# K's last head copied by three engines in 1, 1 and 2 parts, with rewritten first chunks and a split last sum, in a pre-norm window attention

**Profile.** The page is one execution under the profiler, slowest core; times in us unless marked ns, Lnnn a source line. Parts: engine busy times, 40 slices in busy tenths (PEclk is TensorE's granted clock), DMA queues, the critical chain, the costliest instruction groups (busy, mean ns, idle before and its releaser), DMA issues.

```text
span 107.2 us, 3815 instructions
## 1 busy us (share of the span) xinstructions
PE 94.5 (88%) x1402; PEld 76.7 (72%) x1402; DVE 84.8 (79%) x244; ACT 76.5 (71%) x155; POOL 41.9 (39%) x127
## 2 busy tenths in 40 slices
PE   5956997599999899999999999999999999997760
PEld 5840736568888788887878787888888886776650
DVE  6771477698989798998989898989898987688870
ACT  6943778669695959595959595959595959998210
POOL 6635057352332425251516160607070706414330
PEclk9995799999999999999999999999999999999999
DMA  2625001322251525152245134253240223400024
GB/s 73 191 64 171 0 0 44 111 76 83 53 170 50 145 85 178 44 165 62 77 145 154 58 104 130 68 160 83 65 129 21 73 73 76 147 0 9 0 84 136
DMA packets 7622, 9.53 MB, mean 89 GB/s; under 512 B 1619, under 2 KB 7604, under 8 KB 7604
## 3 DMA queue, kind: packets, MB, share of 16 engines
q1 hardware_dynamic: 7604, 9.29, 29.3%
HBM read 3.30 MB, written 3.15 MB: 60 GB/s over the span
## 4 chain that ended last, share of the span: by engine, by line
PE 52%; DVE 5%; issue 5%; ACT 2%; POOL 1%; DVEq 0%; ACTq 0%
PE ps_y L835 10%; PE ps_s L804 10%; PE ps_q L774 9%; PE ps_ok L823 8%; PE ps_v L784 7%; PE ps_x L744 4%; PE ps_ok L766 3%; PE ps_x L844 2%; DVE row_max L597 1%; DVE shifted L606 1%; DVE o_t L636 1%; PE ps_y L755 1%; ACT k_bd L440 1%; ACT k_bd L430 1%; POOL k_bd L350 1%
## 5 line engine op out<-in xcount | busy, mean ns | idle before, releaser
L784 PEld LDWEIGHTS ps_v<-w_qkv_sb,xn_t 128*128 128x128 f32 x128 | 16.7, 192 | 7.3 <-issue 7.2
L475 ACT ACTIVATE expd<-shifted 128x384 f32<-128x384 f32 (+1 forms) x17 | 8.5, 503 | 16.4 <-DVE shifted L606 16.4
L766 PE MATMUL ps_ok<-xn_t,w_qkv_sb 128*32 128x512 f32 x32 | 17.5, 631 | 1.0 <-ACT xn_t L410 1.0
L823 PE MATMUL ps_ok<-v_bd,exp_t 128*32 128x132 f32 x384 | 17.7, 277 | 0.7 <-DVE exp_t L617 0.7
L774 PE MATMUL ps_q<-xn_t,w_qkv_sb 128*128 128x512 f32 x32 | 18.0, 643 | 0.0
L804 PE MATMUL ps_s<-k_bd,q_t 128*32 128x96 f32 x496 | 13.6, 248 | 4.7 <-POOL k_bd L350 2.2
L325 POOL TENSOR_TENSOR mean_sq<-group_stats 96x2 f32<-96x2 f32 x15 | 3.6, 241 | 36.0 <-DVE group_stats L590 35.9
L410 ACT ACTIVATE xn_t<-ps_x,shift,rstd 96x256 f32<-96x256 f32 x32 | 16.2, 555 | 2.0 <-POOL shift L318 1.6
L784 PE MATMUL ps_v<-w_qkv_sb,xn_t 128*128 128x128 f32 x128 | 17.0, 276 | 0.0
L835 PE MATMUL ps_y<-w_m_sb,o_t 128*128 128x96 f32 x120 | 16.5, 280 | 0.2 <-DVE o_t L636 0.2
L576 DVE BATCH_NORM_STATS2 chan_parts<-ps_x 96x6 f32<-96x256 f32 x32 | 12.1, 419 | 5.0 <-PE ps_x L744 3.8
(11 more groups left out here) (64 smaller groups left out, 138.4 us busy)
## 6 DMA issues: line engine op xcount, KB each, us to landing
x_in<-in_x_dram SPq DMA_DIRECT2D x16, 192.0 KB, 2.5
out_dram<-y_out SPq DMA_DIRECT2D x15, 192.0 KB, 2.1
v_bd<-v_sb SPq DMA_DIRECT2D x56, 49.5 KB, 2.0
out_dram<-y_out SPq DMA_DIRECT2D x2, 96.0 KB, 2.2
pair_rel<-in_L_conv_rel_table_dram SPq DMA_DIRECT2D x8, 1.2 KB
w_qkv_sb<-in_L_conv_Wqkv_dram SPq DMA_DIRECT2D x1, 108.0 KB
w_m_sb<-in_L_conv_Wm_dram SPq DMA_DIRECT2D x1, 36.0 KB
w_qkv_sb<-in_L_conv_bqkv_dram SPq DMA_DIRECT2D x1, 1.1 KB
```

What stands on the lines that cost most here:

```text
L766: nc.tensor.matmul(ps_k1, w_qkv_sb[:, C + D:C + 2 * D], xn_t[:, par, :], start=True, stop=True, tile_position=(0, C)).then_inc(k1_done, 1)
L784: last = nc.tensor.matmul(ps_v[:, b, :], xn_t[:, par, b * P:(b + 1) * P], w_qkv_sb[:, 2 * C - D:3 * C], start=True, stop=True)
L823: last = nc.tensor.matmul(ps_o[h * D:(h + 1) * D, b, :, :], exp_t[:, par, b, h, :], v_bd[:, par, :, b, h, :], start=True, stop=True, tile_ ...
```

**Timings so far.**

| | us |
|---|---|
| median of 3 runs | 108.01 (107.94 to 109.68) |
| the profiled execution's own time | 109.02 |
| its span in the profile | 107.2 |
| TensorE busy | 94.5 (88%) |
| VectorE busy | 84.8 (79%) |
| ScalarE busy | 76.5 (71%) |
| GpSimd busy | 41.9 (39%) |
| mean granted TensorE clock | 0.984 |

**Computes.**

```python
def _L0_conv_ref(x, Wqkv, bqkv, Wm, bm, rel_table):      # x: (32 images, 16 groups, 16 tokens, 96)
    q, k, v = jnp.split(x @ Wqkv + bqkv, 3, axis=-1)     # 3 heads of 32 channels
    q = q.reshape(B, G, P, H, DH) * SCALE
    k = k.reshape(B, G, P, H, DH)
    v = v.reshape(B, G, P, H, DH)
    attn = jnp.einsum('bgihd,bgjhd->bghij', q, k)
    bias = rel_table[REL_IDX].reshape(P, P, H).transpose(2, 0, 1)
    attn = jax.nn.softmax(attn + bias[None, None], axis=-1)
    out = jnp.einsum('bghij,bgjhd->bgihd', attn, v).reshape(B, G, P, D)
    return out @ Wm + bm
...
def _gn(v, G=32, eps=1e-05):                             # 32 groups of 3 channels, over one image
    ...
x = x + _L0_conv_ref(_gn(x), Wqkv, bqkv, Wm, bm, rel_table)   # x: (32, 16, 16, 96) float32
```

**Patch.** K's last head: of its four pieces, ScalarE copies j = 3, VectorE j = 2 and GpSimd j = 0 and 1, where ScalarE copied 2 and 3 and GpSimd 0 and 1. From chunk 5 on, GpSimd makes these copies for chunk c - 1 between the inverse root and the shift of chunk c, where they stood behind the shift. The bias is spread over `k_bd` by two DMAs instead of two VectorE copies. The second chunk's variance moves to VectorE. The first five chunks' orders are new on each engine (five written out instead of four on TensorE and VectorE), K's second head of chunk 0 is formed image by image, TensorE has three more dummy products, and the memset of `o_t`'s ones comes earlier. In the last chunk the second half's output product goes to two banks by columns, its sum is two operations, and the normalisations and transposes of the two parts are interleaved.

```diff
--- before.py
+++ after.py
@@ -127,6 +127,7 @@
         x_banks = [bank.rearrange("p b t -> p (b t)") for bank in ps_x]
         s_ps = [bank[:, 0:NB * H * PAIR].rearrange("p (g k) -> p g k", k=PAIR) for bank in (ps_s, x_banks[0])]
         y_ps = [bank[:, 0:NB * C] for bank in (ps_y, x_banks[1])]
+        y_half = (y_ps[1], ps_s)
 
         weights_loaded = sem("weights_loaded")
         out_weights_loaded = sem("out_weights_loaded")
@@ -143,7 +144,7 @@
         eye_ready = sem("eye_ready")
         bias_copied = sem("bias_copied")
         masked_ready = sem("masked_ready")
-        bias_ready = sem("bias_ready")
+        bias_spread = [sem(f"bias_spread{i}") for i in range(2)]
         xt_done = sem("xt_done")
         parts_ready = sem("parts_ready")
         sq_ready = sem("sq_ready")
@@ -153,6 +154,7 @@
         rstd_steps = sem("rstd_steps")
         pool_waited = sem("pool_waited")
         norm_ready = sem("norm_ready")
+        first_image = sem("first_image")
         xn_ready = sem("xn_ready")
         q_done = sem("q_done")
         k1_done = sem("k1_done")
@@ -162,6 +164,7 @@
         k2_t_ready = sem("k2_t_ready")
         k2_act = sem("k2_act")
         k2_pool = sem("k2_pool")
+        k2_dve = sem("k2_dve")
         v_copied = sem("v_copied")
         v_act = sem("v_act")
         v_pool = sem("v_pool")
@@ -181,7 +184,6 @@
         y_pool = sem("y_pool")
 
         ON_POOL = (LAST - 2, LAST - 1)
-        WARM = 2
 
         def n(c):
 
@@ -192,6 +194,12 @@
             if c == LAST:
                 return [(0, 0, NB // 2), (1, NB // 2, NB)]
             return [(0, 0, NB)]
+
+        def columns(half):
+
+            if half == 0:
+                return [(0, NB * C)]
+            return [(0, NB * C // 2), (NB * C // 2, NB * C)]
 
         def uses(c, slots):
 
@@ -228,7 +236,7 @@
 
             def store_half(half):
                 rows = slice(half * P // 2, (half + 1) * P // 2)
-                sp.wait_ge(y_ready, LAST - len(ON_POOL) + 1 + half)
+                sp.wait_ge(y_ready, LAST - len(ON_POOL) + 1 + 2 * half)
                 sp.dma_start(out_dram[LAST][rows, :], y_out[rows, LAST % 2, :]).then_inc(y_stored[LAST % 2], 16)
 
             def load_pair_rel():
@@ -243,6 +251,14 @@
                         src = bass.AP(tensor=rel.tensor, offset=rel.offset + col * H, ap=[[REL * H, GRID], [1, run]])
                         sp.dma_start(dst, src).then_inc(rel_loaded, 16)
 
+            def spread_bias(par):
+
+                first = k_bd[C:P, 1, 0:1, :, :].rearrange("q n h k -> q n (h k)")
+                rest = k_bd[C:P, par, par:PAIRS, :, :]
+                sp.wait_ge(bias_copied, 1)
+                sp.dma_start(rest.rearrange("q n h k -> q n (h k)"),
+                             first.broadcast_to([PAIR, PAIRS - par, H * PAIR])).then_inc(bias_spread[par], 16)
+
             def spread_v(c):
                 par = c % 2
                 if c == 0:
@@ -262,12 +278,14 @@
             load(1)
             sp.wait_ge(dve_consts, 3)
             sp.dma_start(w_qkv_sb[C:C + 1, :], b_qkv.rearrange("(a n) -> a n", a=1)).then_inc(weights_loaded, 16)
+            load_pair_rel()
             load(2)
-            load_pair_rel()
             sp.dma_start(w_m_sb[0:C, :], w_m).then_inc(out_weights_loaded, 16)
             sp.dma_start(w_m_sb[C:C + 1, :], b_m.rearrange("(a n) -> a n", a=1)).then_inc(out_weights_loaded, 16)
             load(3)
             load(4)
+            spread_bias(0)
+            spread_bias(1)
             for c in range(CHUNKS):
                 if X_AHEAD + 2 <= c + X_AHEAD + 2 < CHUNKS:
                     load(c + X_AHEAD + 2)
@@ -310,15 +328,7 @@
                 nc.gpsimd.memset(o_t[C:P, :, :], 1.0).then_inc(ones_ready, 1)
                 pool.wait_ge(ones_ready, 1)
 
-            def norm_first():
-
-                pool.wait_ge(rstd_steps, 3)
-                nc.gpsimd.tensor_tensor(rstd[:, 0, :], var_eps[:, :], mhalf_t[:, :], ALU.pow).then_inc(rstd_steps, 1)
-                pool.wait_ge(rstd_steps, 4)
-                nc.gpsimd.tensor_tensor(shift[:, 0, :], group_stats[:, 0, :], rstd[:, 0, :], ALU.mult).then_inc(norm_ready, 1)
-
-            def norm(c):
-                par = c % 2
+            def variances(c):
                 neg_mean = group_stats[:, 0, :]
 
                 pool.wait_ge(group_copied, n(c))
@@ -328,12 +338,20 @@
                 pool.wait_ge(rstd_steps, 4 * c + 2)
                 pool.sem_inc(pool_waited, 1)
                 nc.gpsimd.tensor_scalar(var_eps[:, :], var[:, :], 0.0, EPS, ALU.max, ALU.add).then_inc(rstd_steps, 1)
+
+            def inverse_root(c):
+                par = c % 2
+
                 if c >= 2:
                     pool.wait_ge(xn_ready, n(c - 2))
                 pool.wait_ge(rstd_steps, 4 * c + 3)
                 nc.gpsimd.tensor_tensor(rstd[:, par, :], var_eps[:, :], mhalf_t[:, :], ALU.pow).then_inc(rstd_steps, 1)
+
+            def mean_shift(c):
+                par = c % 2
+
                 pool.wait_ge(rstd_steps, 4 * c + 4)
-                nc.gpsimd.tensor_tensor(shift[:, par, :], neg_mean, rstd[:, par, :], ALU.mult).then_inc(norm_ready, 1)
+                nc.gpsimd.tensor_tensor(shift[:, par, :], group_stats[:, 0, :], rstd[:, par, :], ALU.mult).then_inc(norm_ready, 1)
 
             def copy_k2(c):
                 par = c % 2
@@ -343,7 +361,10 @@
                     pool.wait_ge(act_zeroed, 1)
                 if c == 1:
                     pool.wait_ge(act_zeroed, 3)
-                pool.wait_ge(norm_ready, min(n(c + 1), CHUNKS))
+                if c + 1 < 5:
+                    pool.wait_ge(norm_ready, n(c + 1))
+                elif c < LAST:
+                    pool.wait_ge(rstd_steps, 4 * (c + 1) + 4)
                 if c >= 2:
                     pool.wait_ge(s_done, n(c - 2))
                 for j in range(PPB // 2):
@@ -369,15 +390,19 @@
 
             make_constants()
             clear_v_slot()
-            norm_first()
-            norm(1)
-            copy_k2(0)
-            norm(2)
             ones_under_o()
-            copy_k2(1)
-            for c in range(3, CHUNKS):
-                norm(c)
-                copy_k2(c - 1)
+            inverse_root(0)
+            mean_shift(0)
+            for c in range(1, CHUNKS):
+                if c >= 2:
+                    variances(c)
+                inverse_root(c)
+                if c < 5:
+                    mean_shift(c)
+                    copy_k2(c - 1)
+                else:
+                    copy_k2(c - 1)
+                    mean_shift(c)
             copy_v_end(LAST - 1)
             copy_k2(LAST)
             copy_v_end(LAST)
@@ -409,6 +434,8 @@
                     dst = xn_t[0:C, par, i * IMG:(i + 1) * IMG].rearrange("c (n b p) -> c n b p", n=pairs, b=NB)
                     last = nc.scalar.activation(dst, src, ACT.Identity, bias=shift[:, par, i:i + 1],
                                                 scale=rstd[:, par, i:i + 1])
+                    if c == 0 and i == 0:
+                        last.then_inc(first_image, 1)
                 last.then_inc(xn_ready, 1)
 
             def copy_k1(c):
@@ -436,9 +463,8 @@
                 act.wait_ge(k2_t_ready, n(c))
                 if c >= 2:
                     act.wait_ge(s_done, n(c - 2))
-                for j in range(PPB // 2, PPB):
-                    last = nc.scalar.copy(k_bd[2 * D:C, par, j::PPB, 2, :], k2_t[j * PAIR:(j + 1) * PAIR, par, :, :])
-                last.then_inc(k2_act, 1)
+                j = PPB - 1
+                nc.scalar.copy(k_bd[2 * D:C, par, j::PPB, 2, :], k2_t[j * PAIR:(j + 1) * PAIR, par, :, :]).then_inc(k2_act, 1)
 
             def copy_v(c):
                 par = c % 2
@@ -482,22 +508,29 @@
             normalised_x(0)
             copy_k1(0)
             normalised_x(1)
+            copy_v(0)
             copy_k0_q(0)
             copy_k2(0)
-            copy_v(0)
-
+
+            normalised_x(2)
+            copy_k1(1)
+            copy_v(1)
+            exponentials(0)
             copy_k0_q(1)
-            copy_k1(1)
-            exponentials(0)
             copy_k2(1)
-            normalised_x(2)
-            copy_v(1)
-
+
+            copy_k1(2)
+            copy_k2(2)
+            normalised_x(3)
+            copy_k0_q(2)
             exponentials(1)
-            copy_k1(2)
-            copy_k0_q(2)
-
-            for c in range(3, CHUNKS):
+            copy_v(2)
+
+            exponentials(2)
+            copy_k1(3)
+            copy_k0_q(3)
+
+            for c in range(4, CHUNKS):
                 copy_k2(c - 1)
                 normalised_x(c)
                 if copied_at_end(c - 1):
@@ -538,24 +571,14 @@
                     last = nc.vector.tensor_copy(first[:, :, :, w, :], src)
                 last.then_inc(bias_copied, 1)
 
-            def spread_bias(par):
-
-                table = k_bd[C:P, :, :, :, :].rearrange("q s n h k -> q s n (h k)")
-                if par == 0:
```

(145 more changed lines are left out.)

**Outcome.** Change in run time: +1.1%.

| | before | after |
|---|---|---|
| median | 108.05 us | 109.15 us (109.10 to 110.09, 7 runs) |
| ratio to before | | 1.0113 (95% interval 1.0083 to 1.0142) |
| profiled execution, its span | 109.02, 107.2 | 110.09, 108.4 |
| TensorE, VectorE, ScalarE, GpSimd busy | 94.5, 84.8, 76.5, 41.9 | 98.1, 88.0, 71.8, 40.8 |

The change made the kernel 1.1% slower. Both profiles show executions about 1 us longer than the median of their kernel, before because the granted clock falls to half for some 3.5 us from about 8.5 us on (mean clock 0.984), after because of a slow start told of at the end, so times are compared by medians, and traces by stretches of the loop.

A forecast was written before the change was run, and what follows sets the result against it. The prediction saw TensorE working nearly without a break from the fifth chunk on, in a period of about 5.5 us. It summed 108.0 - 0.9 (start) - 0.5 (end) + 0.8 (loop) = 107.4 us, range 105.2 to 109.4.

The forecast's parts named there:

- The loop's step: Loop: with GpSimd's copies ahead of its shift, normalising starts 0.2 us later; 0.07 us more in each of 11 chunks, 0.8 lost.
- the rival by which VectorE's copy would hold up GpSimd's: Loop: VectorE's copy delays GpSimd's two by 0.3 us in each of 11 periods, 110.5 us; slower by over 2%: 0.09.
- The start's 0.9 us: First chunks: less VectorE work, transpose and V's product ahead of scores, first product after one image; 0.9 us gained.
- the 1.85 us hole after 15.70 us: Early TensorE stretch from 15.70 us, busy 2.45 us of 4.30; the new start can fill most of its 1.85 us hole.
- the stretch at a clock of 0.79: TensorE's stretch before the one from 15.70 us, said to run partly at a lower clock (0.79).
- 0.2 for the split sum: End of the kernel: splitting the last sum, where two operations take 1.23 us, gains about 0.2 us.
- The end's 0.5 us: End of the kernel: 0.3 us from one ScalarE copy less before the last scores, 0.2 from the split last sum.
- The 0.3 us for ScalarE's lighter load: Before the last scores: one copy less on ScalarE is worth about 0.3 us.

**Why the prediction was wrong.**

**The outcome and its main cause.** The kernel went from 108.05 to 109.15 us; forecast were 107.4. The loss comes from the way in which K's last head is copied: put alone into the kernel before, it costs 1.0 us, and with it undone and all the rest of the change kept the kernel takes 107.86 us. Most of it arises in the loop, from two limits that overlap. The one that binds in the changed kernel is the order on GpSimd. With the two copies ahead of the shift, the loop closes a cycle of V's product, VectorE's transpose, GpSimd's copies (0.61 us), shift (0.19), normalising (1.01), K's second head, Q, V. One round takes 5.61 us, where the loop's period, from one chunk's scores to the next chunk's, was 5.51. With VectorE's copy and its wait taken out and this order kept, the period is still 5.61 and the time 108.83 us. The other limit is TensorE's added wait for VectorE's piece: with only the order undone the period is 5.58 and the time 108.91. With both undone the period is 5.52. From chunk 3's scores to chunk 15's it is 66.13 us with neither, 67.00 with the order alone, 66.82 with the three-way copy and its wait alone, and 67.19 with both. The rest of the loss arises ahead of chunk 3, told of below.

**The loop's step came out in size, in part by luck.** The prediction worked out from durations that normalising would start about 0.2 us later and priced this at 0.07 us a chunk, 0.8 us in all. The period grew by 0.10 us once the slack of the first rounds was used up, and from chunk 3's scores to chunk 14's the traces differ by 0.83 us. The cause was the one named, the shift behind the copies, but the 0.2 us were read at an early chunk, where V's product was followed by normalising after 1.14 us. In the loop it had been 1.22 to 1.28 us and became 1.35, a delay of 0.1 us, which reached the period almost whole instead of by a third. The prediction also named the rival by which VectorE's copy would hold up GpSimd's for 0.3 us a chunk (11 times that, on top of 107.4, is 110.7 and not the 110.5 given); in the loop GpSimd's two copies took 0.61 to 0.62 us beside it, as before, so that did not happen. VectorE's copy was the one that took longer, 0.33 us instead of 0.22.

**A second limit was missed.** The sum had no term for TensorE's added wait, the sixth before the scores. With it behind the wait for GpSimd's copies, the scores started 0.36 us behind those copies, without it 0.25 to 0.26. In the changed kernel this is hidden behind the wait for normalised x, but it takes away what undoing the order would give: with the shift first again the period was 5.58, and with that one wait moved to the front 5.47 and the time 107.55 us. So VectorE's copy itself, 0.22 us in an engine that is busy for 81% of the span, costs nothing that can be seen in the loop.

**The start's 0.9 us failed.** This is the step that turned the sign. The forecast took most of the 1.85 us hole after 15.70 us as time to be won, and pointed at the stretch at a clock of 0.79 ahead of it. The new first chunks and last sum without the new copies gave 107.86 us against 108.01, not the 106.9 that 0.9 us for the start and 0.2 for the split sum would make. Three things were misread or missed.

The fall of the clock belongs to the profiled execution, which took 109.02 us, and to a part of the others. Of 31 further executions of that kernel 11 had a mean clock of 0.984 and took 109.32 to 109.55 us, while 18 had 0.997 or more and took 107.83 to 108.02, so what the three added dummy products prevent is not in a median of 108.0.

VectorE's copy holds up the first chunks. For chunk 2 it stands between the transpose of K's last head and the group means from which GpSimd makes chunk 3's shift. The first two lines are of the kernel with only the new start and end, the other three of the one with the three-way copy, the shift first and the added wait in front:

```profile
19.00 0.32 DVE L585 STREAM_TRANSPOSE k_t<-ps_v 128x128 f32<-128x128 f32 x1 [0.21 <-PE ps_v L829]
19.25 0.12 DVE L607 TENSOR_REDUCE group_stats<-ps_y 96x4 f32<-96x8 f32 x1
```

```profile
18.89 0.32 DVE L584 STREAM_TRANSPOSE k_t<-ps_v 128x128 f32<-128x128 f32 x1 [0.21 <-PE ps_v L846]
19.32 0.22 DVE L597 COPY k_bd<-k_t 32x128 f32<-32x128 f32 x1
19.57 0.16 DVE L619 TENSOR_REDUCE group_stats<-ps_y 96x4 f32<-96x8 f32 x1
```

The group means come 0.68 us behind the start of the transpose instead of 0.25. From chunk 0's scores to chunk 3's it is 15.40 to 15.53 us in the four kernels with the new first chunks and VectorE's copy, and 14.97 and 15.00 in the two without that copy. With the old first chunks it is 15.31 us with the new copies and 15.26 without them.

And the hole was moved, not filled: ScalarE normalises chunk 3 ahead of copying chunk 2's Q, and waits for the shift to do so. In the changed kernel:

```profile
23.04 1.02 ACT L435 ACTIVATE xn_t<-ps_x,shift,rstd 96x256 f32<-96x256 f32 x2 [1.13 <-POOL shift L354]
...
25.32 0.65 PEld L875 LDWEIGHTS ps_s<-k_bd,q_t 128*32 128x32 f32 x32 [0.94 <-ACT q_t L458]
```

Normalising, for which ScalarE has idled 1.13 us, runs to 24.06, Q is ready at 25.26, and TensorE's weight loads for chunk 2's scores have idled 0.94 us when it is. V's product for chunk 2 ran 3.9 us earlier than before (18.82 against 22.73 us), chunk 2's scores 0.08 us, and chunk 3's came 0.07 us later. That another order on ScalarE would keep the lead was only argued, not tried.

An estimate puts a size on this. The kernel before has a span of 106.1 us at full clock, and 76.2 us from chunk 3's scores to its end, so these start at about 29.9 us; with only the new start and end they start at 29.54. In a median execution of the changed kernel (span 107.4, 77.3 us from those scores to the end) they start at about 30.1. So the new first chunks are worth about 0.4 us by chunk 3, and the new copies take more than that back.

**The end's 0.5 us failed too.** The 0.3 us for ScalarE's lighter load before the last scores did not come: from the end of V's last product to the scores it was 1.50 us before and 1.52 after, because GpSimd's copies (0.69 us there) and the wait behind them now end last. V's last product moreover ended 4.17 us behind chunk 14's scores instead of 3.91, behind the later normalising, and that chunk became 0.28 us longer. The 0.2 us for the split sum did not come either: the first of the three sums starts 1.91 us behind GpSimd's sum for chunk 13 in both traces (101.03 to 102.94, and 102.23 to 104.14). Before, the trace names the store of its output buffer as what it waited for; after, it names a product of TensorE, at the same distance. Three sums in a row take 1.21 us where two took 1.23.

**In sum** the terms were -0.9, -0.5 and +0.8 us. The runs show about -0.1 to -0.2 for start and end together, and +1.0 to +1.3 for the copies, of which 0.28 us fall in the last chunk that the forecast had counted as a gain. Told by place, the changed kernel lost about 0.2 us up to chunk 3's scores (the estimate above), 0.83 from there to chunk 14's, 0.28 to chunk 15's and nothing behind them.

**What to carry to other kernels.**

In a balanced loop, trace the cycle through every engine before an operation is put ahead of another: moving 0.6 us of copies ahead of a 0.2 us operation that another engine waits for lengthened every round by 0.09 us (5.61 against 5.52, with the rest of that kernel the same), though the engine that does both is 38% busy. Put a wait that is satisfied early ahead of the one that is satisfied last, and look at the gap behind the last one: here the place of one wait was worth 0.11 us in each period. Two limits that stand close together hide each other: undoing either gave back at most 0.3 us, undoing both 1.3. Look at an operation that is added to each round also in the first rounds: the same 0.22 us copy that cost nothing in the loop delayed chunk 3 by 0.4 to 0.6 us. Before a hole in a profile is priced, see whether the profiled execution has the median's time, and follow each engine's order up to where the gain would have to arrive.

**What the runs showed of the hardware.**

The place of one wait among six on TensorE changed the gap between GpSimd's last copy and the scores from 0.36 to 0.25 us, and the period from 5.58 to 5.47. The Trainium skill's page "Perfetto Trace Analysis", section "Identifying Dependency Chains", says that an instruction which waits on several engines may have further instructions put in front of it for the additional conditions. The gaps agree with that, though no trace here shows those instructions.

VectorE's copy took 0.33 us where GpSimd's copies had begun 0.04 us before it, and 0.22 us where no copy of GpSimd's ran beside it; in the last chunk, where it began 0.02 us first, it kept its 0.22 us and GpSimd's two copies took 0.69 us instead of 0.62. The Trainium skill's page "SBUF — State Buffer", section "Terms", has these two engines share a port pair that one of them locks for a full instruction, so that the other blocks. The traces agree in which of the two is held, with delays of 0.07 to 0.11 us, less than one of the other engine's copies takes (0.22 and 0.29 us).

At the start the granted clock of these profiles does not tell the rate of TensorE's products. It reads 1.00 there in all eight, and yet the first eight passes over 128 columns take 0.26 us each:

```profile
1.16 2.08 PE L793 MATMUL ps_q<-warm_t 128*128 128x128 f32 x8 [1.16 <-DVE warm_t L555]
```

In six of the profiles the passes from 6.4 to 6.6 us on take 0.13 to 0.15 us. In the profiled execution of the changed kernel, and in that of the kernel with only the order undone, the slow rate lasted to about 9 us. The first row is of the changed kernel, the second shows the same eight passes in the kernel with only the new start and end:

```profile
7.04 1.91 PE L793 MATMUL ps_q<-warm_t 128*128 128x128 f32 x8
```

```profile
6.56 1.06 PE L769 MATMUL ps_q<-warm_t 128*128 128x128 f32 x8
```

That is 0.24 against 0.13 us a pass. Chunk 0's scores then started at 15.56 us instead of 14.54, and this execution took 110.09 us, 0.9 more than the median. What kept the rate low is open.
